# Reordering the splits and low-rank products of a gated block, and moving row copies to GpSimd

### Which function is being tuned?

```python
def reference(x, i0, i1, i2, i3, ...):                     # cut
    # layer 0, F = 1376, rank 16; lora(t, A, B) = ((t @ A[i].T) @ B[i].T) * 0.5
    gate = x @ W_gate.T + lora(x, A_gate, B_gate)
    up   = x @ W_up.T   + lora(x, A_up, B_up)
    act  = silu(gate) * up
    x = x + act @ W_down.T + lora(act, A_down, B_down)
    # layer 1, rank 16, low rank alone
    x = x + (x @ B1[i1].T) @ A1[i1].T
    # layer 2, rank 32
    x = x + x @ W2.T + 0.5 * (x @ A2[i2]) @ B2.T
    # layer 3, rank 16, with a bias
    x = x + x @ W3.T + bias + (x @ A3[i3].T) @ B3[i3].T
    return x
```

### Which lines change?

ScalarE and VectorE take the silu and product of the second chunk before the split of piece 10, and the split of `down_a` moves behind the split of piece 12. TensorE moves the second chunk's LoRA matmuls to the front, and all low-rank products of down (`down_low`) behind the pairs 11, 12 and 13, the last of them behind pair 14. The gathers wait for pieces 8 and 10 instead of 7 and 9, and the two gathers for the layers 1 and 3 (`l1_b`, `l3_b`), and the load `l2_b`, fetch 32 rows, not 96 or 98. GpSimd copies the high block of these rows and subtracts for the rest, each behind ScalarE's copy, which covers 32 rows and comes earlier in ScalarE's list for the layers 2 and 3. The bias has a load of its own behind piece 2, and a ScalarE copy and VectorE subtraction early on.

```diff
@@ SyncE
             for n in range(15):
                 piece(n)
+                if n == 2:
+                    sp.dma_start(l3_b_raw[ROWS:L3_ROWS, :], l3_bias).then_inc(bias_landed, 16)
@@ GpSimd
-            pool.wait_ge(w_landed[7], 16)
+            pool.wait_ge(w_landed[8], 16)
             gather("down_a", down_a_raw[:, :])
             gather("down_b", w_raw[TAIL:P, TAIL_AT:TAIL_AT + HID])
+            pool.wait_ge(w_landed[10], 16)
             gather("l1_a", l1_a_raw[:, :])
             gather("l1_b", l1_b_raw[:, :])
-            pool.wait_ge(w_landed[9], 16)
             gather("l2_a", l2_a_raw[:, :])
             gather("l3_a", l3_a_raw[:, :])
-            gather("l3_b", l3_b_raw[:, :])
+            gather("l3_b", l3_b_raw[0:BLOCK, :])
+            def l_rows(name, rows, raw, copies):
+                high = rows[0:BLOCK, :].bitcast(F32)
+                pool.wait_ge(b_hi, B_N[name])
+                for block in range(1, copies + 1):
+                    nc.gpsimd.tensor_copy(rows[block * BLOCK:(block + 1) * BLOCK, :], high).then_inc(l_rows_ready, 1)
+                nc.gpsimd.tensor_tensor(rows[(copies + 1) * BLOCK:(copies + 2) * BLOCK, :], raw, high,
+                                        ALU.subtract).then_inc(l_rows_ready, 1)
+            l_rows("l1", l1_b_rows, l1_b_raw[:, :], 1)
+            l_rows("l2", l2_b_rows, l2_b_raw[:, :], 2)
+            l_rows("l3", l3_b_rows, l3_b_raw[0:BLOCK, :], 1)
@@ ScalarE
             copy(x_hl[:, 0, :], x_raw(0, KT)).then_inc(x_hi, 1)
+            act.wait_ge(bias_landed, 16)
+            copy(l3_b_rows[ROWS:L3_ROWS, :], l3_b_raw[ROWS:L3_ROWS, :]).then_inc(bias_hi, 1)
...
             unit_hi(9, None)
-            a_hi("down_a", down_a_cols, down_a_raw[:, 0:(FT - 1) * RANK], RANK)
+            silu(1)
             unit_hi(10, None)
-            silu(1)
             act_hi_part(1, CHUNK_TILES[1])
             unit_hi(11, None)
+            unit_hi(12, None)
             silu(2)
-            unit_hi(12, None)
+            a_hi("down_a", down_a_cols, down_a_raw[:, 0:(FT - 1) * RANK], RANK)
+            unit_hi(13, None)
+            unit_hi(14, None)
             act.wait_ge(act_transposed, CHUNKS)
             copy(act_tail[0:TAIL, :], banks[0:TAIL, ACT_T, tile(2)]).then_inc(act_tail_ready, 1)
             act_hi_part(2, CHUNK_TILES[2][:2])
-            unit_hi(13, None)
+            b_hi_rows(gathered["l1_b"], l1_b_rows[0:BLOCK, :], l1_b_raw[:, :])
+            unit_hi(15, 0)
+            unit_hi(15, 1)
             act.wait_ge(low_done, LOW_N["down"])
             nc.scalar.activation(act_tail[TAIL:P, :], low("down", slice(0, BLOCK)), ACT.Copy,
                                  scale=L0_SCALE).then_inc(down_t_ready, 1)
-            unit_hi(14, None)
-            b_hi_rows(gathered["l1_b"], l1_b_rows[:, :], l1_b_raw[:, :])
-            unit_hi(15, 0)
-            unit_hi(15, 1)
             a_hi("l2_a", l2_a_cols, l2_a_raw[:, :], RANK2)
             unit_hi(16, 0)
             unit_hi(16, 1)
+            b_hi_rows(l2_b_landed, l2_b_rows[0:BLOCK, :], l2_b_raw[:, :])
             x_copy("down", 0)
...
             unit_hi(17, 1)
+            b_hi_rows(gathered["l3_b"], l3_b_rows[0:BLOCK, :], l3_b_raw[0:BLOCK, :])
             for h in range(2):
                 act.wait_ge(x1_transposed, h + 1)
                 x_hi_half(X1_T[h], 2 * h)
-            b_hi_rows(l2_b_landed, l2_b_rows[0:ROWS, :], l2_b_raw[:, :])
...
-            b_hi_rows(gathered["l3_b"], l3_b_rows[:, :], l3_b_raw[:, :])
@@ VectorE (its l1_b, l2_b and l3_b subtractions are removed as well)
             unit_lo(9, None)
-            a_lo("down", down_a_cols, down_a_raw[:, 0:(FT - 1) * RANK], RANK)
+            product(1)
             unit_lo(10, None)
-            product(1)
             act_lo_part(1, CHUNK_TILES[1])
             unit_lo(11, None)
+            unit_lo(12, None)
             product(2)
-            unit_lo(12, None)
+            a_lo("down", down_a_cols, down_a_raw[:, 0:(FT - 1) * RANK], RANK)
+            unit_lo(13, None)
+            unit_lo(14, None)
             act_lo_part(2, CHUNK_TILES[2][:2])
-            unit_lo(13, None)
             a_copies("l1_a", l1_a_cols, l1_a_raw[:, :])
-            unit_lo(14, None)
@@ TensorE
             gate_up_lora(0)
+            gate_up_lora(1, last=False)
             pe.wait_ge(x_lo, X_N["x"])
...
             gu_split(8, 0)
-            gu_split(8, 1)
-            gate_up_lora(1)
+            gu_split(8, 1).then_inc(gate_up_done, 1)
             gu_split(9, 0)
             gu_split(9, 1)
-            down_low(0)
+            act_transpose(1)
             gu_split(10, 0)
-            act_transpose(1)
             gu_split(10, 1)
             gate_up_lora(2)
+            down_pair(11)
+            down_pair(12)
+            down_pair(13)
+            act_transpose(2)
+            down_low(0)
             down_low(1)
-            down_pair(11)
-            act_transpose(2)
-            down_pair(12)
+            down_pair(14)
             down_low(2)
-            down_pair(13)
-            down_pair(14)
             pe.wait_ge(tail_landed, 16)
             pe.wait_ge(gathered["down_b"], 16)
             pe.wait_ge(down_t_ready, 1)
```

More of the change, by code:

```diff
@@ L70 @@
 ROWS, L3_ROWS = 3 * BLOCK, 3 * BLOCK + 2
-ROWS_OF = {"gu_a": P, "gu_b": BLOCK, "down_a": P, "down_b": BLOCK, "l1_a": P, "l1_b": ROWS, "l2_a": P, "l3_a": P,
-           "l3_b": L3_ROWS}
+ROWS_OF = {"gu_a": P, "gu_b": BLOCK, "down_a": P, "down_b": BLOCK, "l1_a": P, "l1_b": BLOCK, "l2_a": P, "l3_a": P,
+           "l3_b": BLOCK}
 G = len(GATHERS)
@@ L92, in lora_chain_program @@
     l3_w = dram("l3_w", [KT // 2, P, 2 * HID])
-    l2_b = dram("l2_b", [ROWS, HID])
+    l2_b = dram("l2_b", [BLOCK, HID])
+    l3_bias = dram("l3_bias", [2, HID])
     tables = {
@@ L102, in lora_chain_program @@
         "l3_a": dram("l3_a", [N_L3 * P, KT * RANK]),
-        "l3_b": dram("l3_b", [N_L3 * RANK + 1, HID]),
+        "l3_b": dram("l3_b", [N_L3 * RANK, HID]),
     }
@@ L147, in lora_chain_program @@
         gu_b_rows = sb("gu_b_rows", [ROWS, FFN], F32R)
-        l1_b_raw = sb("l1_b_raw", [ROWS, HID])
+        l1_b_raw = sb("l1_b_raw", [BLOCK, HID])
         l1_b_rows = sb("l1_b_rows", [ROWS, HID], F32R)
-        l2_b_raw = sb("l2_b_raw", [ROWS, HID])
+        l2_b_raw = sb("l2_b_raw", [BLOCK, HID])
         l2_b_rows = sb("l2_b_rows", [P, HID], F32R)
@@ L207, in lora_chain_program @@
         l2_b_landed = sem("l2_b_landed")
+        bias_landed = sem("bias_landed")
+        bias_hi = sem("bias_hi")
+        bias_ready = sem("bias_ready")
         gathered = {n: sem(f"{n}_gathered") for n in GATHERS}
@@ L226, in lora_chain_program @@
         b_ready = sem("b_ready")
+        l_rows_ready = sem("l_rows_ready")
         low_done = sem("low_done")
@@ L251, in lora_chain_program @@
         B_N = {"gu0": 1, "gu1": 2, "gu2": 3, "l1": 4, "l2": 5, "l3": 6}
+        B_COPIED_N = {"gu0": 1, "gu1": 2, "gu2": 3}
+        L_ROWS_N = {"l1": 2, "l2": 5, "l3": 7}
         LOW_N = {"gu": 1, "down": 2, "l1": 3, "l2": 4, "l3": 5}
@@ L486, in _ @@
             lo(x_hl[:, 1, :], x_raw(0, KT), x_hl[:, 0, :]).then_inc(x_lo, 1)
+            dve.wait_ge(bias_hi, 1)
+            lo(l3_b_rows[ROWS:ROWS + 1, :], l3_b_raw[ROWS:ROWS + 1, :],
+               l3_b_rows[ROWS:ROWS + 1, :]).then_inc(bias_ready, 1)
             a_copies("gu_a", gu_a_cols, gu_a_raw[:, :])
@@ L501, in _ @@
             unit_lo(9, None)
-            a_lo("down", down_a_cols, down_a_raw[:, 0:(FT - 1) * RANK], RANK)
+            product(1)
             unit_lo(10, None)
-            product(1)
             act_lo_part(1, CHUNK_TILES[1])
             unit_lo(11, None)
+            unit_lo(12, None)
             product(2)
-            unit_lo(12, None)
+            a_lo("down", down_a_cols, down_a_raw[:, 0:(FT - 1) * RANK], RANK)
+            unit_lo(13, None)
+            unit_lo(14, None)
             act_lo_part(2, CHUNK_TILES[2][:2])
-            unit_lo(13, None)
             a_copies("l1_a", l1_a_cols, l1_a_raw[:, :])
-            unit_lo(14, None)
-            dve.wait_ge(b_hi, B_N["l1"])
-            lo(l1_b_rows[2 * BLOCK:ROWS, :], l1_b_raw[0:BLOCK, :], l1_b_rows[0:BLOCK, :]).then_inc(b_ready, 1)
             unit_lo(15, 0)
@@ L526, in _ @@
                 x_lo_half(X_N["x1"][h], X1_T[h], 2 * h)
-            dve.wait_ge(b_hi, B_N["l2"])
-            lo(l2_b_rows[ROWS:P, :], l2_b_raw[0:BLOCK, :], l2_b_rows[0:BLOCK, :]).then_inc(b_ready, 1)
             dve.wait_ge(t_hi, T_HI_N["l2"] - 1)
@@ L540, in _ @@
             unit_lo(19, 1)
-            dve.wait_ge(b_hi, B_N["l3"])
-            lo(l3_b_rows[2 * BLOCK:ROWS + 1, :], l3_b_raw[2 * BLOCK:ROWS + 1, :],
-               l3_b_rows[2 * BLOCK:ROWS + 1, :]).then_inc(b_ready, 1)
             dve.wait_ge(t_hi, T_HI_N["l3"] - 1)
@@ L589, in gu_split, with gate_up_lora @@
                         for dst, col in ((gate_bank(c), at), (up_bank(c), at + width)):
```

(38 more changed lines are left out.)

### What did one profiled run look like?

One profiled execution on the slowest core, in us unless ns is written; L12 is line 12 of the kernel. 1 busy time (PEld: TensorE's weight loads), 2 busy tenths in 40 slices (PEclk: granted clock), 3 DMA queues, 4 the chain that ended last, 5 costly groups with the idle time before them and its releaser, 6 DMA issues.

```text
span 59.3 us, 810 instructions; the slowest of 8 cores (58.2 to 59.3 us)
## 1 busy us (share of the span) xinstructions
PE 50.5 (85%) x299; PEld 39.1 (66%) x299; DVE 33.5 (57%) x57; ACT 29.3 (49%) x55; POOL 11.0 (19%) x15
## 2 busy tenths in 40 slices
PE   1999999999986999953859799999989899899820
PEld 1993852463424788733737799898969799689710
DVE  3020040024999996902772895979963794798610
ACT  2700400006759847008507929699248569945320
POOL 4007500000005888888100000000000000000000
PEclk9999999999999999999999999999999999999999
DMA  0796989999999999999999999995000000000022
GB/s 0 183 344 159 293 265 321 286 264 363 346 347 327 319 352 303 328 336 328 330 277 283 301 278 281 283 379 224 11 0 11 6 0 0 6 0 0 0 75 102
DMA packets 3940, 12.31 MB, mean 208 GB/s; under 512 B 680, under 2 KB 952, under 8 KB 3936
## 3 DMA queue, kind: packets, MB, share of 16 engines
q1 hardware_dynamic: 3392, 11.27, 60.9%
q0 software_dynamic: 400, 0.97, 6.2%
q10 hardware_dynamic: 144, 0.01, 0.2%
HBM read 12.00 MB, written 0.26 MB: 207 GB/s over the span
## 4 chain that ended last, share of the span: by engine, by line
DMA 38%; DVE 19%; PE 18%; ACT 9%; issue 6%; SPq 5%; ACTq 0%
DMA w_raw<-gu 24%; PE banks L552 15%; DMA down_a_raw<-down_a,index 14%; DVE w_hl L431 11%; SPq L271 5%; ACT w_hl L316 4%; DVE l_b_rows L431 2%; PE banks L648 2%; PE banks L606 2%; DVE act_hl L431 1%; DVE act_nat L458 1%; ACT act_hl L316 1%; DVE t_l L431 1%; DVE x_hl L431 1%; ACT x_hl L316 1%
## 5 line engine op out<-in xcount | busy, mean ns | idle before, releaser
L431 DVE TENSOR_TENSOR w_hl<-w_raw,w_hl 128x512 fp32r<-128x512 f32 (+2 forms) x19 | 18.4, 985 | 4.5 <-ACT w_hl L316 3.4
L552 PE MATMUL banks<-w_hl,x_hl 128*128 128x256 f32 (+2 forms) x90 | 17.1, 326 | 1.0 <-ACT w_hl L316 0.7
L316 ACT ACTIVATE w_hl<-w_raw 128x512 fp32r<-128x512 f32 (+2 forms) x19 | 16.0, 858 | 1.2 <-DMA w_raw<-gu 1.1
L552 PEld LDWEIGHTS banks<-w_hl,x_hl 128*128 128x128 f32 x90 | 13.3, 189 | 2.9 <-issue 1.9
L552 PE MATMUL banks<-w_raw 128*128 128x512 f32 x20 | 10.5, 656 | 0.1
L552 PE MATMUL banks<-w_hl,act_hl 128*128 128x256 f32 x60 | 8.6, 293 | 0.0
L552 PE MATMUL banks<-warm 128*128 128x256 f32 x32 | 7.3, 374 | 1.2 <-DVE warm L476 1.2
L552 PEld LDWEIGHTS banks<-w_hl,act_hl 128*128 128x128 f32 x60 | 7.6, 190 | 0.5 <-DVE w_hl L431 0.2
L552 PEld LDWEIGHTS banks<-warm 128*128 128x128 f32 x32 | 5.7, 251 | 2.2 <-DVE warm L476 1.2
L552 PEld LDWEIGHTS banks<-w_raw 128*128 128x128 f32 x20 | 3.5, 202 | 3.6 <-issue 1.9
L290 POOL DMA_INDIRECT down_a_raw<-down_a,index x1 | 1.7, 1691 | 11.5 <-DMA w_raw<-gu 11.5
(11 more groups left out here) (68 smaller groups left out, 53.6 us busy)
## 6 DMA issues: line engine op xcount, KB each, us to landing
w_raw<-gu SPq DMA_DIRECT2D x7, 512.0 KB, 12.7
w_raw<-down_pairs SPq DMA_DIRECT2D x5, 512.0 KB, 17.1
w_raw<-l_w SPq DMA_DIRECT2D x4, 512.0 KB, 16.5
w_raw<-gu SPq DMA_DIRECT2D x2, 704.0 KB, 15.8
w_raw<-piece SPq DMA_DIRECT2D x1, 448.0 KB, 5.4
w_raw<-piece SPq DMA_DIRECT2D x1, 320.0 KB, 3.0
out<-out_nat SPq DMA_DIRECT2D x2, 128.0 KB, 1.8
w_raw<-down_tail SPq DMA_DIRECT2D x1, 192.0 KB, 16.5
```

What stands on the lines that cost most here:

```text
L316: return nc.scalar.activation(dst, src, ACT.Copy)
L431: return nc.vector.tensor_tensor(dst, src, hi.bitcast(F32), ALU.subtract)
L552: return nc.tensor.matmul(dst, stationary, moving, start=start, stop=True, skip_group_check=True)
```

### What were the times without the change?

| | us |
|---|---|
| median of 3 runs | 60.95 (60.72 to 61.25) |
| the profiled execution | 61.09 |
| its span, slowest core (core 3) | 59.3 (cores: 58.2 to 59.3) |
| TensorE matmul busy | 50.5 (85%) |
| VectorE busy | 33.5 (57%) |
| ScalarE busy | 29.3 (49%) |
| GpSimd busy | 11.0 (19%) |
| share of the chain that ended last: DMA, VectorE, TensorE, ScalarE | 38%, 19%, 18%, 9% |

### What was expected?

The prediction took TensorE's in-order stream, with holes, as the bound where the change acts. Gains of 2.9 and 0.2 us less costs of 0.5 and 0.3 made 2.3 us: 60.95 to 58.6 us, range 57.5 to 60.3.

### What happened to the run time?

The edit saved 3.4% of the run time.

The kernel takes 58.92 us (58.78 to 59.21, 4 runs), against 61.02 us before in the same comparison: ratio 0.966, 95% interval 0.960 to 0.972, so 2.1 us faster. 58.6 us was forecast, in a range of 57.5 to 60.3.

A forecast was written before the change was run, and what follows sets the result against it.

The forecast's parts named there:

- The gather of `down_a` makes the holes, 2.9 us, straight on the path: Layer 0 down: the 8.41 us gather holds up ScalarE and VectorE, idling TensorE 2.9 us; nearly all should go.
- the 0.71 and 0.54 us of idle time: TensorE idle before the transposes at 30.83 and the second low-rank products at 32.99, counted in the 2.9 us.
- Piece 10 should be in by about 24 us: Weight stream: some 6.3 MB moved by about 22.5 us, plus 1.5 us for the spread between queues.
- the later gather would still be in before it is wanted: Gather of `down_a`: starts about 1.5 us later but is wanted some 3 us later.
- the sum: Whole kernel: 2.9 - 0.5 + 0.2 - 0.3 = 2.3 us gained, 60.95 becoming 58.6 us.
- It gives back 0.5 us at the down tail: Before the down tail: only pair 14 separates the low-rank parts, so TensorE waits for the 0.27 us ScalarE copy.
- 0.3 us for the bias load and new waits: Cost of one more issue among the weight issues and of new waits, 0.3 us together.
- 0.2 us of the row subtraction at the end counts: Kernel end: a 0.69 us row subtraction leaves VectorE; TensorE has other matmuls, so perhaps 0.2 us counts.
- GpSimd's copies have several microseconds of slack: Row copies moved to GpSimd: several microseconds of slack, no term in the sum.
- The rival: Late gathers behind piece 10: `l1_b` holds ScalarE over 3 us, 61.8 us; slower by over 1% had chance 0.07.

### Why the prediction came close, and which of its steps was wrong

The main cause of the 2.1 us is the reordering of the layer 0 lists: put alone into the kernel before, it makes it 1.9 us faster (ratio 0.970, 0.962 to 0.977). The whole change shortened the stretch from the first transposes of activations to those of the residual from 20.67 to 18.44 us on the median core, the reordering alone to 19.35. The other 0.9 us comes with the row part, 32 rows fetched in place of 96 and copied on GpSimd: the new kernel with its gathers released by pieces 7 and 9, as before, has 18.46. That core 7 of the new kernel moves 11.91 MB, and core 3 of the old one 12.31, is a likely reason; no run parts the smaller fetches from the copies. The time of the slowest core shows only 0.2 us of this 0.9, within the intervals.

**"The gather of `down_a` makes the holes, 2.9 us, straight on the path": the step that failed.** It read one core and gave one cause to all its idle time. That core (core 3) had begun its first low-rank products earliest, at 12.4 us, where others began at up to 14.3; the gather came in at 25.8 to 26.9 us on every core, so the core that was first waited longest. It had 3.1 us of idle time in the stretch, the median core 1.5 and the least affected 0.9. And the gather was only a part of the cause. With the gathers simply released two pieces earlier, and nothing else changed, the kernel gained 0.8 us (0.3 to 1.3 by the interval) and the stretch fell to 19.83 us. The rest is mostly order: silu and product of the second chunk stood behind both splits of piece 10, so their transposes came late, ScalarE waited 2.5 us for them, and its splits for the pairs behind came late too. With the new kernel's silu, product and transposes alone put back to their old places, gather out of the way, the stretch was 19.94 us, 1.5 us more, and the gain fell from 2.1 to 0.8 us (ratio 0.987, 0.972 to 1.002). So the place of silu, product and transposes is worth 1.5 us of the stretch where no wait for the gather is left. The 19.83 us of the earlier gather agree only roughly, since there ScalarE waited 0.5 to 1.4 us for piece 10 on seven cores; the eighth had 19.16. The prediction had this product and its transposes in the rows, as the 0.71 and 0.54 us of idle time, but put them down to the gather.

**"Piece 10 should be in by about 24 us": right.** Where ScalarE waited for it, with the gather issued behind piece 8, it came in at 23.8 to 24.9 us; with the gather moved forward, at 25.1 to 26.1. That the later gather would still be in before it is wanted was right too: in the new kernel ScalarE splits `down_a` at 29.5 to 31.0 us, with no wait for the gather on any core.

**Why the sum was still near.** Partly by luck. Idle time as the rows list it fell by 1.0 us on the median core (1.5 to 0.45), but the stretch by 2.2. Part of the difference stands inside rows: 24 matmuls of the pairs 13 and 14 took 3.35 us from their start to the next row's before (0.140 us each), 36 of the pairs 11 to 13 take 4.32 us after (0.120 each), which reads as short waits for splits that have gone. The 12 split matmuls of piece 10 took 2.28 us on core 5 before and 2.02 on core 7 after. The two LoRA matmuls (0.46 us) left the stretch too, but that shortened nothing: with them back it was 18.53 us and the time 59.02. So 2.9 us was too much for the listed idle time of most cores and left out what the rows hide. And the core that was read fell by more than was forecast: the longest stretch went from 22.30 to 18.81 us, while the slowest core of the new kernel is another, which had begun 1.9 us later.

**"It gives back 0.5 us at the down tail": right.** The new idle time is 0.45 us on all 8 cores.

**"0.3 us for the bias load and new waits": not measured by itself.** From the start to the first transposes both kernels take 8.5 us, so nothing of it shows there.

**"0.2 us of the row subtraction at the end counts": the end gained 0.3 us, mostly for another reason.** With the rows on ScalarE and VectorE again the end was 0.1 us longer and the time no different (ratio 0.966, as the new kernel). With the reordering alone the end was 15.83 us, against 15.79 in the new kernel and 16.09 before: VectorE had no splits left when the residual was done. Nor is the gain safe. With only the two LoRA matmuls moved back, which stand far ahead of it, the end was 16.16 us, as GpSimd's copies ran into VectorE's splits on most cores.

**"GpSimd's copies have several microseconds of slack": true for when they must be ready, but they are not free.** They run against VectorE's splits: two of these took 1.70 us in place of 1.29 beside them, and on one core TensorE then waited 0.50 us.

**The rival, late gathers of the layer 1 rows holding ScalarE, was real but small.** It named over 3 us and 61.8 us. With the row copies put back and 96 rows fetched, ScalarE waited 1.66 and 1.93 us for them on two of the four cores read, and TensorE 1.35 and 1.61 us ahead of the tail, of which 0.45 are there without it; the time was 59.12 us. With 32 rows in the new kernel ScalarE's waits for them were 0.2 and 0.4 us, on two cores, and 0.2 to 1.4 us on six cores in the execution with the two LoRA matmuls moved back. The time barely knows. A likely reason, which no run isolates, is that such waits end at about the same time and strike the cores that started early, while in the new kernel's profile the slowest core is the one that started last: core 7, whose first gather let TensorE begin at 14.2 us, against a median of 12.9. What these runs can't tell is whether putting the gathers' waits back changes the time: 59.28 us, ratio 0.979 (0.965 to 0.993), with an unchanged stretch on six cores.

### What carries over to other kernels?

Where several cores run the same program, read a hole on all of them: if it ends at about the same time everywhere though the cores began apart, it points to a transfer, and the core that started first shows it largest. A hole with a long gather at its end may be an order problem as well; look at who else waits in the same stretch (here ScalarE, 2.5 us for transposes), and move the producer of the next stage (silu, product, transposes) ahead of bulk work such as splits. Rows of many matmuls hide waits: compare their microseconds per matmul, not only the idle times.

### What did the runs show of the hardware?

GpSimd and VectorE slow each other where both read SBUF. VectorE's timeline of the kernel after, core 7, then GpSimd's:

```profile
36.82 2.37 DVE L456 TENSOR_TENSOR w_hl<-w_raw,w_hl 128x512 fp32r<-128x512 f32 x2 [0.34 <-ACT w_hl L339]
...
39.36 1.29 DVE L456 TENSOR_TENSOR w_hl<-w_raw,w_hl 128x512 fp32r<-128x512 f32 x2
...
45.08 0.76 DVE L456 TENSOR_TENSOR x_hl<-banks,x_hl 128x256 fp32r<-128x256 f32 x2 [0.28 <-ACT x_hl L339]
```

```profile
37.03 1.60 POOL L329 TENSOR_TENSOR l_b_rows<-l_b_raw,l_b_rows 32x512 fp32r<-32x512 f32 x1
...
41.87 1.26 POOL L329 TENSOR_TENSOR l_b_rows<-l_b_raw,l_b_rows 32x512 fp32r<-32x512 f32 x1
...
45.34 1.28 POOL L329 TENSOR_TENSOR l_b_rows<-l_b_raw,l_b_rows 32x512 fp32r<-32x512 f32 x1
```

Two split subtractions take 1.29 us alone and 2.37 us beside GpSimd's subtraction, which itself takes 1.60 us instead of 1.26. Without row work on GpSimd the same two take 1.29 us. The 2.37 us are near the sum of what the two engines need alone, 1.29 and 1.26 us, as if they took turns. On core 1, where GpSimd was first by 0.06 us, it was not slowed and took 1.26 us, and VectorE still 2.36:

```profile
36.15 1.26 POOL L329 TENSOR_TENSOR l_b_rows<-l_b_raw,l_b_rows 32x512 fp32r<-32x512 f32 x1
```

```profile
36.21 2.36 DVE L456 TENSOR_TENSOR w_hl<-w_raw,w_hl 128x512 fp32r<-128x512 f32 x2
```

The subtraction of `x_hl`, with one operand in a PSUM bank, takes 0.76 us beside GpSimd's work as it did before. The Trainium skill, "GPSIMD Engine Reference", section "Key points", says that GpSimd shares its SBUF interfaces with VectorE, with contention for VectorE instructions in a 2-port mode or with two SBUF inputs; by that rule, these rows agree.

GpSimd's copies, with one input, do it too. Core 1 of the kernel after: VectorE, GpSimd, then TensorE, timelines.

```profile
38.69 1.70 DVE L456 TENSOR_TENSOR w_hl<-w_raw,w_hl 128x512 fp32r<-128x512 f32 x2
```

```profile
39.02 1.84 POOL L328 CAST l_b_rows<-l_b_rows 32x512 fp32r<-32x512 f32 x2 [1.60 <-ACT l_b_rows L339]
```

```profile
40.78 0.44 PE L672 MATMUL banks<-identity,x_nat 128*128 128x128 f32 x2 [0.50 <-DVE x_nat L499]
```

The two subtractions take 1.70 us in place of 1.29, and GpSimd's two copies 1.84 us in place of the 1.35 of core 7. Here it reached the path: TensorE waited 0.50 us for VectorE's residual copy, and this core's end is 16.28 us against a median of 15.79.

The 32 x 512 subtraction of the rows takes 1.26 us on GpSimd alone and 0.68 us on VectorE. The same page of the Trainium skill, section "Engine selection", calls GpSimd about twice slower for operations with two inputs; these rows agree, with a factor of 1.9.

A gather beside weight traffic is long in coming: 8.41 us from issue for `down_a` on core 3 of the kernel before (6.9 to 8.4 us by core) with 303 to 352 GB/s moving, 8.05 us for the first gather on core 7 of the kernel after with 252 to 335 GB/s. The Trainium skill, "DMA: Bandwidth & Descriptors", section "Anatomy of one DMA — SWDGE (gpsimd) path", fits one DMA from GpSimd with about 2 us and the bytes at 436 GB/s, some 2.2 us for the 96 KB of `down_a` as an estimate. This case differs, and the measurement decides; no run here shows a gather on idle queues.
